# Causal attention between two expert layers: float32r score operands with four heads per tile, masks and rotation on GpSimd, and one spread list of jobs

### Which function is being tuned?

```python
x = x + 0.5 * ffn(layernorm(x))       # x: 8 x 512 x 128, float32
x = x + attn(layernorm(x))
x = x + 0.5 * ffn(layernorm(x))

# attn: 16 heads of 8, 4 key heads, 512 positions
q, k, v = split(x @ wqkv.T)
q, k = rotary(rms_norm(q)) * gain, rotary(rms_norm(k))
probs = softmax(causal(q @ k.T / sqrt(8)))
y = probs @ v
out = rms_norm(y) @ wproj.T

# ffn: top 2 of 8 experts (capacity 640 of 4096 tokens, hidden 512), and a shared expert (hidden 1024)
out = (silu(x @ sg) * (x @ su)) @ sd + scatter(w * (silu(xg @ rg) * (xg @ ru)) @ rd)
```

### What was edited?

- Attention: q and k are cut into a high and a low float32r part (rows high, high, low against high, low, high, and a row for the maximum: 25 of 32 rows). Four heads, one of each key head, share a tile of 128 rows, and the key tile of each key head is zero in the rows of the other three. A score matmul still has 128 rows and as many columns as before. Tiles of q, k and v are threefold.
- The mask matmuls go, but for the maxima of the first 256 queries: behind the exponentials GpSimd sets the masked triangle to zero (an affine select on the diagonal blocks, 160 of them), and for the later queries VectorE takes the maximum by an instruction that adds a causal pattern from SBUF.
- LayerNorm of the input, rotation, root refinement and scale of batches 1 to 7 go from VectorE to GpSimd; the root comes from ScalarE (Ln, then Exp) for all batches. ScalarE copies q in float32r twice and VectorE makes the low part.
- Maxima are placed twice for each batch (two sets of four heads at a time). The loop is gone: every job of every batch has a time in slots, with an offset by its name and a further one by the engine, and each engine runs its own jobs sorted by that time.
- Expert layers: units 19 to 38 (the routing) and the last eight units multiply the whole float32 h; GpSimd makes no low parts of h behind unit 18. The routing's VectorE steps are spread over two more units. The two rows that come back for a token are both added by VectorE, where GpSimd summed them first.

```diff
...
@@ -41,12 +41,14 @@
 FAR = float(1 << 20)
 ROWS = BATCH * SEQ
 MASKED = -1e30
-HS = 64
-NEG_ROW = 32
+RG = 32
+NEG_ROW = 24
 SEG = SHT
 assert SEG == 2 * RT
 BEFORE = 6
 RUN = 8
+ROUTE = 19
...
@@ -54,11 +56,9 @@
 ROW = DIM + NE
 XR = 3
 SECTIONS = [(c, None) for c in range(BEFORE)] + [(None, e) for e in range(NE)] + [(c, None) for c in range(BEFORE, CHUNKS)]
-WHOLE = tuple(range(SEG))
+WHOLE = (*range(SEG), *range(ROUTE, LIST + 1), *range(UNITS - SEG, UNITS))
 SPLIT = [n for n in range(UNITS) if n not in WHOLE]
-ROUTE = 19
-LIST = ROUTE + 17
-LOW_POOL = [n for n in SPLIT if n < LIST + 1]
+LOW_POOL = [n for n in SPLIT if n < ROUTE]
 LOW_DVE = [n for n in SPLIT if n not in LOW_POOL]
 FIRST = SEG + 2
...
@@ -424,11 +409,6 @@
                             pool.tensor_tensor(lo[:, 0, :], raw[:, 0, :], hi[:, 0, :], ALU.subtract)
                             pool.tensor_tensor(lo[:, 1, :], raw[:, 1, :], hi[:, 1, :], ALU.subtract).then_inc(S["w_low_gu"], 1)
-                        def sum_back(c):
-                            pool.wait_ge(s_back[c], 32 * (f + 1))
-                            pool.tensor_tensor(back[c][:, 0], back[c][:, 0], back[c][:, 1], ALU.add).then_inc(S["r_summed"], 1)
...
@@ -462,8 +442,6 @@
                         split_low(7)
                         for e in range(4, NE):
                             put_rows(e)
-                        for c in range(CHUNKS):
-                            sum_back(c)
...
@@ -810,11 +809,12 @@
                         def add_routed(c):
-                            dve.wait_ge(S["r_summed"], C0 + c + 1)
+                            dve.wait_ge(s_back[c], 32 * (f + 1))
                             xc = x[:, TPB * c:TPB * (c + 1), :]
                             if c < CHUNKS - 1:
                                 dve.wait_ge(S["x_added"], C0 + c + 1)
-                            dve.tensor_tensor(xc, xc, back[c][:, 0], ALU.add).then_inc(S["r_added"], 1)
+                            mine.link(dve.tensor_tensor(xc, xc, back[c][:, 0], ALU.add))
+                            dve.tensor_tensor(xc, xc, back[c][:, 1], ALU.add).then_inc(S["r_added"], 1)
...
+                qn = t_("qn", [P, TPB, NH, RG], F32R)
+                kn = t_("kn", [P, TPB, NKV, RG], F32R)
+                qt = [t_(f"qt{i}", [P, REP, SEQ], F32R) for i in range(3)]
+                kt = [t_(f"kt{i}", [P, NKV, SEQ], F32R) for i in range(3)]
+                v1 = [t_(f"v1{i}", [P, TPB, NKV, 32]) for i in range(3)]
...
-                MAX = [(t, h, n, P * (t + 1)) for g in range(GROUPS) for t, n in enumerate((4, 2, 1, 1))
-                       for h in range(REP * g, REP * (g + 1), n)]
+                SETS, HALVES = REP, 2
+                grp = lambda g: slice(RG * g, RG * (g + 1))
+                MAX = [(q, h, 1) for q in (3, 2) for h in range(2 * NKV)] + [(1, h, 2) for h in range(0, 2 * NKV, 2)] +\
+                      [(0, h, 4) for h in range(0, 2 * NKV, 4)]
                 NM = len(MAX)
+                NALL = HALVES * BATCH * NM
...
+                KEPT = {(r, k): (c, o) for c, lot in enumerate(SCORES) for r, k, o in lot}
+                KEY_ORDER, KEY_MASKS = (0, 1, 3, 2), (2, 4, 4, 5)
+                LEAD = 2 * NS + 2
+                SLOTS = SETS * BATCH * NS
+                PERIOD = SETS * NS
...
+                PREPARE = {
+                    0: [("norm_x",)], 2: [("turn_x",)], 3: [("project", 0)], 4: [("project", 1)], 5: [("keep_v",), ("square",)],
+                    6: [("mean_square",)], 7: [("norm",)], 8: [("rotate", 0), ("rotate", 1)], 9: [("rotate", 2), ("rotate", 3)],
+                    10: [("rotate", 4)], 11: [("high_q", 0), ("high_q", 1), ("stack_k",)], 12: [("low_q",), ("turn_k",)],
+                    13: [("turn_q", 0)], 14: [("turn_q", 1)], 15: [("turn_q", 2)], 18: [("turn_q", 3)],
+                }
+                WHEN = {'norm_x': -0.9, 'turn_x': 0.7, 'project': 0.8, 'square': 0.5, 'mean_square': 0.6, 'norm': -0.7, 'rotate': 1.0, 'high_q': 0.9, 'low_q': 0.6, 'stack_k': 0.2, 'turn_k': 0.8, 'turn_q': 1.0, 'keep_v': 0.7, 'place': -0.45, 'maximum': -1.0, 'scores': 0.15, 'values': 0.6, 'keep_o': 0.85, 'turn_y': 0.5, 'turn_out': 0.8, 'add_out': 1.8}
...
+                    jobs = []
+                    add = lambda at, name, *args: jobs.append((at, len(jobs), name, args))
+                    for u in sorted(PREPARE):
+                        for name, *args in PREPARE[u]:
+                            late = name == "keep_v" or (name, *args) in (("turn_q", 2), ("turn_q", 3))
+                            add(1 - LEAD if late else u - PERIOD - LEAD, name, 0, *args)
+                            for b in range(1, BATCH):
+                                add(u + PERIOD * (b - 1) - LEAD + WHEN[name], name, b, *args)
...
-                            sofar += weights["maximum"]
+                            add(NS * q + c + WHEN["scores"], "scores", q, c)
+                        for c in range(TPB):
+                            add(NS * (q + 1) + c + WHEN["values"], "values", q, c)
+                        add(NS * (q + 1) + TPB - 1 + WHEN["keep_o"], "keep_o", q)
+                        add(NS * (q + 2) - 1 + WHEN["turn_y"], "turn_y", q)
+                    for b in range(BATCH):
+                        add(PERIOD * (b + 1) + NS + WHEN["turn_out"], "turn_out", b)
...
+                def turns(jobs, later):
+                    for at, _, name, (i, *args) in sorted((at + later.get(name, 0), k, name, args) for at, k, name, args in ORDER):
+                        if name in jobs:
+                            jobs[name](i, *args)
...
+                        def norm_x(b):
...
+                                    i = TPB * b + t
+                                    last = pool.tensor_scalar(xa[:, t, :], x[:, i, :], stat[:, 0, i:i + 1], stat[:, 1, i:i + 1],
+                                                              ALU.subtract, ALU.mult)
+                                last.then_inc(A["xa_made"], 1)
...
+                        def rotate_(b, n):
+                            if b > 0:
+                                rotate(pool, mine, b, n)
...
+                        def scores(q, c):
+                            pool.wait_ge(A["exp_made"], NS * q + c + 1)
+                            at = pm[q % 2][:, c, :]
+                            if c < 2:
+                                diag, pattern = at.rearrange("p (r q) -> p r q", r=2)[:, :, 0:P], [[0, 2], [1, P]]
+                            elif c == NS - 1:
+                                diag, pattern = at.rearrange("p (r q) -> p r q", r=NKV)[:, :, 0:P], [[0, NKV], [1, P]]
+                            else:
+                                diag, pattern = at.rearrange("p (r k q) -> p r k q", r=2, q=P)[:, :, 0:2, :], [[0, 2], [0, 2], [1, P]]
+                            pool.affine_select(out=diag, in_=diag, pattern=pattern, base=0, channel_multiplier=-1,
+                                               compare_op=ALU.is_ge, fill=0.0).then_inc(A["masked"], 1)
...
+                        def norm(b):
+                            act.wait_ge(A["ms_made"], b + 1)
+                            act.activation(ms[:, 0, :], ms[:, 1, :], ACT.Ln).then_inc(A["logs_made"], 1)
+                            act.wait_ge(A["logs_made"], b + 1)
+                            act.activation(ms[:, 2, :], ms[:, 0, :], ACT.Exp, scale=-0.5).then_inc(A["roots_made"], 1)
+                        def high_q(b, n):
+                            act.wait_ge(A["rotated"], b + 1)
+                            if b > 0:
+                                act.wait_ge(A["q_turned"], SETS * b)
+                            act.copy(qn[:, :, :, n * HD:(n + 1) * HD], rot[:, :, 0:NH, :]).then_inc(A["q_high"], 1)
+                        def turn_q(b, i):
+                            act.wait_ge(A["q_turned"], SETS * b + i + 1)
+                            act.copy(qt[b % 3][:, i, :], ps[:, BM, :]).then_inc(A["q_kept"], 1)
...
+                        def low_q(b):
+                            dve.wait_ge(A["q_high"], 2 * b + 1)
+                            dve.tensor_tensor(qn[:, :, :, 2 * HD:3 * HD], rot[:, :, 0:NH, :], qn[:, :, :, 0:HD], ALU.subtract)\
+                               .then_inc(A["q_low"], 1)
+                        def maximum(m):
+                            half, (t, h, w) = m // NM % HALVES, MAX[m % NM]
+                            keys = P * (t + 1)
+                            if m == 0:
+                                dve.wait_ge(A["set_up"], 1)
+                            dve.wait_ge(A["m_made"], m + 1)
+                            if w > 1:
+                                last = dve.tensor_reduce(negm[:, half, t, h:h + w],
+                                                     ps[:, BX + m % 2, 0:w * keys].rearrange("p (h k) -> p h k", k=keys), AX, ALU.max, negate=True)
                             else:
...
+                                last = dve.tensor_tensor_reduce(
```

(134 more changed lines are left out.)

452 lines of the change are left out of this document (166 added, 286 removed), and 2 rows, old and new, of the table SCORES.

### Where does the old version spend its time?

One profiled execution on the slowest core, in us unless ns is written; L12 is line 12 of the kernel. 1 busy time (PEld: TensorE's weight loads), 2 busy tenths in 40 slices (PEclk: granted clock), 3 DMA queues, 4 the chain that ended last, 5 costly groups with the idle time before them and its releaser, 6 DMA issues. The chain is left out here.

```text
span 1067.8 us, 18775 instructions
## 1 busy us (share of the span) xinstructions
PE 936.2 (88%) x6691; PEld 685.4 (64%) x6691; DVE 740.8 (69%) x1425; ACT 614.1 (58%) x1023; POOL 472.2 (44%) x436
## 2 busy tenths in 40 slices
PE   3998899999943769999989999999699889999996
PEld 2676689998732435555555555554366668889984
DVE  5548677886786887777777887683244693788766
ACT  3555246776523447867666867757455533667653
POOL 2384457767522105161515241000136543776854
PEclk9999899999965699999999999999889999999998
DMA  8151112331500000000000000000033320223117
GB/s 239 40 177 28 45 30 50 95 91 45 158 15 0 1 2 2 2 1 3 2 4 2 2 2 1 3 1 2 11 99 94 104 64 11 54 78 108 41 61 211
DMA packets 79902, 52.85 MB, mean 49 GB/s; under 512 B 13376, under 2 KB 72640, under 8 KB 79808
## 3 DMA queue, kind: packets, MB, share of 16 engines
q1 hardware_dynamic: 73216, 39.68, 12.9%
q0 software_dynamic: 5120, 10.82, 3.7%
q10 hardware_dynamic: 1472, 1.12, 0.4%
HBM read 31.28 MB, written 20.19 MB: 48 GB/s over the span
## 5 line engine op out<-in xcount | busy, mean ns | idle before, releaser
L1408 DVE TENSOR_REDUCE a_negm<-ps 128x1 bf16<-128x384 f32 (+3 forms) x352 | 217.8, 640 | 65.9 <-PE ps L1502 63.4
L516 ACT ACTIVATE silu<-ps 128x512 f32<-128x512 f32 (+1 forms) x256 | 132.8, 519 | 219.1 <-PE ps L950 218.5
L786 DVE TENSOR_TENSOR h<-ps,silu 128x512 f32<-128x512 f32 (+1 forms) x256 | 150.5, 588 | 153.2 <-ACT silu L516 150.4
L1313 ACT ACTIVATE a_pm<-ps 128x1024 f32<-128x1024 f32 x160 | 164.1, 1028 | 77.0 <-PE ps L1523 75.3
L1500 PE MATMUL ps<-a_kt,a_qt 128*128 128x384 bf16 (+3 forms) x512 | 138.2, 313 | 17.5 <-DVE a_negm L1408 15.5
L523 ACT CAST h_hi<-h 128x320 fp32r<-128x320 f32 (+1 forms) x240 | 126.7, 528 | 28.1 <-DVE h L786 28.1
L1521 PE MATMUL ps<-a_qt,a_kt 128*128 128x384 bf16 (+3 forms) x512 | 116.4, 302 | 8.2 <-DMA a_qt<-a_nmt 3.9
L406 POOL TENSOR_TENSOR h_lo<-h,h_hi 128x512 fp32r<-128x512 f32 x58 | 78.5, 1355 | 98.2 <-ACT h_hi L523 98.1
L793 DVE TENSOR_TENSOR h_lo<-h,h_hi 128x320 fp32r<-128x320 f32 (+1 forms) x182 | 115.8, 636 | 0.0
L1500 PEld LDWEIGHTS ps<-a_kt,a_qt 128*128 128x128 bf16 x512 | 51.3, 101 | 95.4 <-DVE a_negm L1408 65.2
L1502 PE MATMUL ps<-mask_qk,ident_b 128*128 128x128 bf16 x512 | 101.1, 226 | 0.0
(11 more groups left out here) (239 smaller groups left out, 2132.1 us busy)
## 6 DMA issues: line engine op xcount, KB each, us to landing
routed_rows<-zero SPq DMA_DIRECT2D x16, 512.0 KB, 5.7
first<-routed_rows SPq DMA_DIRECT2D x20, 256.0 KB, 5.1
xn_rows<-xn SPq DMA_DIRECT2D x16, 256.0 KB, 2.4
wraw<-rg SPq DMA_DIRECT2D x16, 256.0 KB, 3.0
wraw<-ru SPq DMA_DIRECT2D x16, 256.0 KB, 3.6
wraw<-rd SPq DMA_DIRECT2D x16, 256.0 KB, 4.0
wraw<-routed_rows SPq DMA_DIRECT2D x12, 256.0 KB, 4.5
x<-x_in SPq DMA_DIRECT2D x4, 512.0 KB, 9.7
```

The costliest lines, as they stand in the source:

```text
L516: act.activation(s_[:, n % 2, 0:width(n)], ps[:, 2 * (n % 2), 0:width(n)], ACT.Silu).then_inc(S["silu_made"], 1)
L786: dve.tensor_tensor(h_[:, n % SPLITS, 0:w], ps[:, 2 * (n % 2) + 1, 0:w], s_[:, n % 2, 0:w], ALU.mult)\
L1313: act.activation(pm[j % 2][:, c, :], ps[:, bank:bank + 2, :].rearrange("p b c -> p (b c)"), ACT.Exp, scale=SC).then_inc(A["exp_made"], 1)
L1408: dve.tensor_reduce(negm[:, t, h:h + w], src, AX, ALU.max, negate=True).then_inc(A["m_reduced"], 1)
```

### How fast was the old version?

| what | value |
|---|---|
| time, median of 3 | 1070.05 us (1067.91 to 1070.26) |
| profiled execution | 1069.62 us, span 1067.8 us |
| TensorE matmul busy | 936.2 us (88%) |
| TensorE weight load busy | 685.4 us (64%) |
| VectorE busy | 740.8 us (69%) |
| ScalarE busy | 614.1 us (58%) |
| GpSimd busy | 472.2 us (44%) |
| exponentials (L1313) | 160 of 1028 ns, first start 392.3 us, last 758.3 us |
| maxima placed (L1305), once for each batch | first 387.8 us, last 727.3 us |
| outputs of attention (L1421), once for each batch | first 461.2 us, last 766.9 us |
| mean granted TensorE clock | 0.950 of full speed |

### What was predicted before the run?

TensorE was taken to pace steady attention and VectorE its start; -20 (TensorE) - 12 (start of attention) + 5 (expert layers) = -27 us gave 1043 us, with a range of 1012 to 1078.

### Did it help?

The kernel now needs 3.3% less time.

The changed kernel takes 1034.1 us (median of 4 runs, 1032.55 to 1036.61) against 1070.15 us before (1067.91 to 1070.47). The ratio is 0.967, with a 95% interval of 0.9644 to 0.9695. The profiled execution has a span of 1030.6 us, 37.2 us less than before.

What follows compares the result with a forecast made beforehand.

Steps and rivals of the forecast that it cites:

- -20 us in TensorE's steady work: Steady attention: removed mask matmuls less the float32r cost leave 9 to 32 us of TensorE time; 20 us taken.
- The masks' 46 us: Attention on TensorE: 768 of 1024 mask matmuls go, at 0.06 us each, 46 us less.
- The price of float32r, 14 us and perhaps 23 more: Attention's 1024 score matmuls: 0.014 us more each, 14 us; if weight loads set a floor, 23 us for the 256 narrowest.
- 128 columns as dear as 512: Attention's 256 score matmuls of 128 columns: 0.22 us each in float32r, 0.16 more than before, 41 us in all.
- The strongest way to the other side: Attention: dear narrow float32r matmuls, selects holding TensorE up and late GpSimd rotation give about 1085 us; slower had chance 0.20.
- the rival: Attention loses what the masks gave, through float32r cost, selects and late GpSimd rotation: about 1085 us; slower had chance 0.20.
- A start of attention 12 us shorter: Start of attention, paced by VectorE: losing the splits and the rotation shortens it by about 12 us.
- Expert layers 5 us slower: Expert layers: 56 more units with whole h cost 8 us; fewer steps and a shorter end give back 3.

### Why was the prediction right, and where its reasons were not?

The forecast was 1043 us and faster; measured are 1034.1 us. The direction and the rough size held, but the sum had the gain in the wrong places: -20 us in TensorE's steady work, where nothing was gained, -12 at the start of attention, where it was 21.5, and +5 in the expert layers, which became 15.5 shorter. That the total came within 9 us is luck: two terms are off by 20 us each, in opposite directions.

**The main cause of the outcome** is at the seams of the program, not in the steady part. With the expert layers of before put back, the changed kernel took 1049.6 us: 15.5 of the 36 us are theirs. With one batch's 44 maxima instead of 22 ahead of the first exponential it took 1044.9 us: the shorter lead ahead of that exponential is 10.8 us. A steady batch takes 48.97 us, against 48.86 before: the steady part of attention gave nothing. From the first norm of attention to its last exponential the traces have 441.9 us before, 425.4 after and 439.1 with all 44 maxima ahead, so the lead is 13.7 of the 16.5 us that attention won there. The undone parts aren't an additive account, and the few us that are left weren't isolated.

**The masks' 46 us.** The step was 768 mask matmuls of 0.06 us. TensorE's pace and the sign were right; the term was too small: with the masks put back the run took 1090.1 us, 56 more, or 73 ns each, and the steady batch 56.4 us in place of 49.0. Of the 7.4 us that a batch lost, 4.1 were not the masks' own time: with a mask between each two of them, the exponentials' score matmuls took 0.235 us on average in place of 0.171.

**The price of float32r, 14 us and perhaps 23 more.** This is the term that failed. It was read from six float32r matmuls in a row, 0.147 us each. In attention a float32r matmul often stands alone between matmuls of other kinds. In one steady batch, I summed the time from each matmul's start to the next one's, less the idle time shown, by kind:

| columns | before, bfloat16 maxima | after, float32r maxima | after, float32r scores, in groups | the same scores with masks between |
|---|---|---|---|---|
| 512 | 0.220 us | 0.359 us | 0.265 us | 0.322 us |
| 384 | 0.168 | 0.302 | 0.228 | 0.263 |
| 256 | 0.111 | 0.188 | 0.124 | 0.206 |
| 128 | 0.056 | 0.151 | 0.070 | 0.148 |

Before, 128 score matmuls took 17.6 us of a batch and its 128 masks 10.0. After, the 128 take 27.0 us and the 32 masks 1.8. So float32r costs 9.4 us, 7.1 of them in the maxima, and the masks save 8.2; all other matmuls save 1.5, and idle time is 0.4 longer. That is why a batch is as long as it was. Over eight batches float32r costs 75 us of TensorE's time by this account, where 14 to 37 had been forecast. TensorE's timeline of the kernel after shows a lone matmul, with the group of scores behind it:

```profile
571.95 0.50 PE L1489 MATMUL ps<-a_kt,a_qt 128*128 128x512 f32 x1
572.29 0.74 PE L1510 MATMUL ps<-a_qt,a_kt 128*128 128x128 f32 x4
572.86 0.40 PE L1489 MATMUL ps<-a_kt,a_qt 128*128 128x512 f32 x1
573.19 0.64 PE L1524 MATMUL ps<-a_pm,a_v 128*32 128x256 f32 x8
```

512 columns alone take 0.34 us (571.95 to 572.29), and four of the group, with 1024 columns between them, 0.57. The weight load itself is the sign to look for. In the groups of the kernel before, and then after:

```profile
L1500 PEld LDWEIGHTS ps<-a_kt,a_qt 128*128 128x128 bf16 x512 | 51.3, 101 | 95.4 <-DVE a_negm L1408 65.2 <-issue 21.1 <-ACT a_qt L1285 0.8
```

```profile
L1489 PEld LDWEIGHTS ps<-a_kt,a_qt 128*128 128x128 f32 x512 | 99.5, 198 | 69.8 <-DVE a_negm L1399 30.0 <-issue 21.6 <-DVE a_negm L1396 13.9
```

A float32r load of 128x128 takes 198 ns and a bfloat16 one 101, and the difference of 0.1 us is about what a lone matmul costs more. That the exposed load is the cause of the difference is argued from these rows. Two things were shown by runs. A place between other matmuls makes the same float32r matmul dearer (the last two columns of the table). And the same kernel with bfloat16 score operands took 1008.8 us, 25 less, with 46.4 us a batch and TensorE idle for up to 6 of them, as it then waited for GpSimd's parts of k and for VectorE's maxima. The Trainium skill, "TensorE: Matmul & The Clock Gate", section "Weight-path perf modes — Fast Weight Load (FWL) and DoubleRow", says that the fast weight load is on when there are 128 weights and the type isn't FP32; the loads of 101 and 198 ns agree, if float32r counts as FP32 there.

**128 columns as dear as 512.** The strongest way to the other side, to 1085 us, had 0.22 us for a float32r matmul of 128 columns. It took 0.151 alone, near the 0.147 that the sum had as its upper bound. The selects and the rotation on GpSimd didn't hold TensorE up: its matmuls have no wait for GpSimd from 370 to 700 us, and the weight loads ahead of the values wait 3.9 us for selects in all of that time. GpSimd is busy 25 of 49 us, and a select of 128x512 takes 0.64 us. That part of the rival didn't come.

**A start of attention 12 us shorter** was right in kind and too small: it was 21.5 us. The step took it from the splits and the rotation that leave VectorE. The larger part was the list's new lead, which the step left out: 16.1 us of it came from 22 maxima rather than 44 ahead of the first exponential.

**Expert layers 5 us slower** was wrong in sign: they are 15.5 us faster. The step priced the whole h on TensorE at 0.15 us a unit (one slice of 128 hidden channels, 128 of them in a layer), and by the starts it is so: a unit of nine instructions takes 2.10 us in the second layer after the change, and one with the whole h 2.26. But TensorE did not set the end of those stretches before; it was idle for 7.8 of the 54.7 us from unit 20 to unit 36. Two things did. In the routing, VectorE stood still beside GpSimd: the same instruction of 128x256 took 1.36 us beside a GpSimd subtraction and 0.43 without, and putting such subtractions back into the routing alone took 1041.6 us, 7.5 more, with a spread of 8.5 us over the runs. And the end of a layer was held up: with the low part of h between the last h and the output again, and GpSimd's sums of the routed rows beside VectorE's adds, the kernel took 1042.1 us, 8.0 more. Which of these two carries the 8.0 was not separated. The Trainium skill, "GPSIMD Engine Reference", section "1. Specifications", gives the SBUF interfaces as shared with VectorE, with contention for instructions with two SBUF inputs. The traces agree: the product h, with one input from PSUM, takes 0.69 us in the run with the subtractions and without them, and the instruction with both inputs in SBUF is the one that grows.

By the start of the routed experts a layer was 6.9 and 6.5 us ahead of the kernel before, and by their end only 1.7 and 2.8. The gathers of rows (30 in a row on GpSimd, 1.3 to 1.4 us apart, 40 us) begin when the index list is ready, and the list was only 4 us earlier, since it now stands two units later. GpSimd makes a low part of routed weights behind the gathers, and TensorE waited for it (first layer, then second; no such wait before the change):

```profile
PE ps L950 <- POOL wlo L410: 3.8, 1, 3.8
PE ps L950 <- POOL wlo L410: 3.2, 1, 3.2
```

Timeline of GpSimd after, with the first gather and the last of the second layer:

```profile
869.51 1.17 POOL L400 DMA_INDIRECT first<-xn_rows,gidx  x1 [58.42 <-DVE gidx L743]
...
909.34 1.07 POOL L400 DMA_INDIRECT first<-xn_rows,gidx  x1 [0.30 <-issue]
910.43 1.27 POOL L409 TENSOR_TENSOR wlo<-wraw,whi 128x512 fp32r<-128x512 f32 x1
```

### What carries over to other kernels?

Price a matmul from rows in which it stands as it will stand: the same float32r matmuls took 0.171 us on average among their own kind and 0.235 with a mask between each two. Taking a small matmul out can be worth more than its own time, and it depends on what its neighbours are. When the steady part has one full engine, look at the seams: how much of the next stage's work stands ahead of its first critical instruction, and what stands between the last product and the output. That GpSimd is idle doesn't make an elementwise instruction there free: here its price was on VectorE, on the instructions with both inputs in SBUF beside it.

### What did the hardware show that I had not expected?

- Behind a float32r score matmul a bfloat16 mask of 128 columns took 39 ns itself (2.5 us for 64), below the 0.06 us that it took between bfloat16 ones; yet each added mask cost 73 ns of the run, because the float32r matmuls around it grew.
- VectorE's maximum with the causal pattern, one input from PSUM and one from SBUF, took 688 ns for 512 columns and 558 for 384, as long as the plain reduction in the kernel before (689 and 556), and the tail that reads its result 85 ns more. The longest of 128 took 693 ns, though GpSimd was busy for half of each batch.
